# The last row tile's sum and its VectorE work in two halves of 128 columns

## The edit

Tile ten's sum is formed as two groups of 11 matmuls, each over 128 of the 256 columns, in two PSUM banks (columns 0 to 127 in bank 3, columns 128 to 255 in bank 5). VectorE reads each half, applies the slope, adds the residual and takes the statistics of 128 columns as soon as that half is there. The output of tile nine stands between the two halves. One aggregation joins the two halves' statistics, and the rest (variance, power, final scaling, store) is as before. A small buffer holds the statistics of the halves.

```diff
--- before.py
+++ after.py
@@ -137,6 +137,7 @@
         coef = sb("coef", [P, T])
         nhalf = sb("nhalf", [P, 1])
         stats = sb("stats", [P, 4, 6])
+        halfstats = sb("halfstats", [P, KD, 6])
         mv = sb("mv", [P, 4, 2])
         veps = sb("veps", [P, 4, 1])
         rstd = sb("rstd", [P, 4, 1])
@@ -1260,10 +1261,33 @@
                 if s - 1 in FIN5:
                     finish_out(FIN5[s - 1])
             norm_n(READY5)
-            for i in range(len(FIN4) + len(READ5), T):
+            for i in range(len(FIN4) + len(READ5), T - 1):
                 read_n(i)
                 norm_n(i)
                 finish_out(i - 1)
+
+            def end_half(m):
+
+                r, i, g = kk(T - 1), T - 1, G - 1
+                n, c0, c1 = i - tiles(g)[0], m * P, (m + 1) * P
+                v = vbuf[0:r, i % 4, c0:c1]
+                dve.wait_ge(x1n_ready.sem, T)
+                dve.wait_ge(sum_done.sem, NC + T + m)
+                nc.vector.scalar_tensor_tensor(out=v, in0=psum[0:r, NB3[(i + m) % 3], c0:c1], scalar=rden[0:r, g, n:n + 1],
+                                               in1=x1n(i)[0:r, c0:c1], op0=ALU.mult, op1=ALU.add).then_inc(gat_read.sem, 1)
+                dve.wait_ge(gat_read.sem, NC + T + m)
+                own.link(nc.vector.scalar_tensor_tensor(out=v, in0=v, scalar=SLOPE, in1=v, op0=ALU.mult, op1=ALU.max))
+                own.link(nc.vector.tensor_tensor(v, v, x_all[0:r, i, c0:c1], ALU.add))
+                own.link(nc.vector.bn_stats(halfstats[0:r, m, :], v))
+
+            end_half(0)
+            finish_out(T - 2)
+            end_half(1)
+            r = kk(T - 1)
+            nc.vector.memset(idle[:, :], 0.0)
+            own.link(nc.vector.bn_aggr(mv[0:r, (T - 1) % 4, :], halfstats[0:r, :, :]))
+            nc.vector.tensor_scalar(veps[0:r, (T - 1) % 4, :], mv[0:r, (T - 1) % 4, 1:2], LN_EPS, None, ALU.add)\
+                .then_inc(NG.var_ready.sem, 1)
             finish_out(T - 1)
 
         @block.tensor
@@ -1779,8 +1803,21 @@
             sum_n(CROSS, 0, 8)
             den(5)
             sum_n(CROSS, 8, T)
-            for i in range(CROSS + 1, T):
+            for i in range(CROSS + 1, T - 1):
                 sum_n(i, 0, T)
+
+            def sum_half(m):
+
+                r, n = kk(T - 1), T - 1 - tiles(G - 1)[0]
+                pe.wait_ge(gat_read.sem, NC + T - 3 + m)
+                for j in range(T):
+                    q = kk(j)
+                    last = nc.tensor.matmul(psum[0:r, NB3[(T - 1 + m) % 3], m * P:(m + 1) * P], buf(G - 1)[0:q, j, n * P:n * P + r],
+                                            Wh[1][0:q, j, m * P:(m + 1) * P], start=(j == 0), stop=(j == T - 1))
+                last.then_inc(sum_done.sem, 1)
+
+            sum_half(0)
+            sum_half(1)
 
 
 # ---- launch: one core; inputs and outputs as the reference has them ----
```

## The program it belongs to

```python
def _L3_gnn_ref(inputs, adj, W_stack):
    def _gat_layer(x, W, adj):
        proj = x @ W
        Wh, Ws = jnp.split(proj, 2, axis=-1)
        scores = Wh @ Ws.T
        a = jax.nn.softmax(scores, axis=-1) * adj
        out = a @ Wh
        out = out + x
        return jax.nn.leaky_relu(out, NEG_SLOPE)
    x = inputs
    for l in range(W_stack.shape[0]):
        x = _gat_layer(x, W_stack[l], adj)
    return x
...
    x = _layernorm(x + _L3_gnn_ref(x, adj, L3_gnn_W_stack), axis=-1)
```

## Where the time went without the edit

| | us |
|---|---|
| median of three runs | 473.91 |
| the profiled execution's own time | 474.03 |
| its span in the profile | 472.2 |
| TensorE busy (matmuls) | 461.6 (98%) |
| TensorE busy (weight loads) | 302.9 (64%) |
| VectorE busy | 373.1 (79%) |
| ScalarE busy | 231.3 (49%) |
| GpSimd busy | 189.2 (40%) |

### Profiler output for the unedited kernel

One profiled execution on the slowest core, in us unless ns is written; L12 is line 12 of the kernel. 1 busy time (PEld: TensorE's weight loads), 2 busy tenths in 40 slices (PEclk: granted clock), 3 DMA queues, 4 the chain that ended last, 5 costly groups with the idle time before them and its releaser, 6 DMA issues.

```text
span 472.2 us, 5614 instructions
## 1 busy us (share of the span) xinstructions
PE 461.6 (98%) x1838; PEld 302.9 (64%) x1838; DVE 373.1 (79%) x830; ACT 231.3 (49%) x408; POOL 189.2 (40%) x186
## 2 busy tenths in 40 slices
PE   8999999999999999999999999999999999999993
PEld 7999755545555588787544444554557546778882
DVE  4688799999998689858137746999955697899984
ACT  6979529991888543333434532442333475342200
POOL 1444665631425036954001541452440073456641
PEclk9999999999999999999999999999999999999999
DMA  8856310001359100000000000000000000000001
GB/s 304 279 177 184 128 36 0 1 1 59 117 185 202 32 0 1 0 1 1 0 1 0 0 1 1 1 0 0 1 1 1 0 1 1 0 20 16 22 24 40
DMA packets 16500, 21.73 MB, mean 46 GB/s; under 512 B 9328, under 2 KB 13060, under 8 KB 16472
## 3 DMA queue, kind: packets, MB, share of 16 engines
q1 hardware_dynamic: 14648, 19.28, 13.2%
q10 hardware_dynamic: 1360, 1.31, 0.8%
q0 software_dynamic: 464, 0.79, 0.7%
HBM read 19.99 MB, written 1.39 MB: 45 GB/s over the span
## 4 chain that ended last, share of the span: by engine, by line
PE 75%; DVE 18%; issue 4%; DMA 1%; POOL 1%; ACT 0%; SPq 0%; POOLq 0%; DVEq 0%
PE psum L1590 16%; PE psum L1433 11%; PE psum L1394 11%; PE psum L1690 8%; PE psum L1375 6%; PE psum L1627 6%; PE psum L1570 3%; DVE ST L1082 3%; PE psum L1302 3%; PE psum L1542 2%; PE psum L1456 2%; PE psum L1661 2%; DVE rm L1031 2%; PE psum L1484 2%; DVE stats L782 1%
## 5 line engine op out<-in xcount | busy, mean ns | idle before, releaser
L1590 PE MATMUL psum<-QT,xT 128*128 128x512 f32 (+3 forms) x264 | 108.0, 542 | 0.0
L459 POOL TENSOR_TENSOR es<-es,ST 128x512 f32<-128x512 f32 (+3 forms) x60 | 75.9, 1265 | 55.2 <-ACT ST L658 53.5
L653 ACT ACTIVATE ST<-psum 128x512 f32<-128x512 f32 (+3 forms) x66 | 36.1, 546 | 91.6 <-DVE rm L1031 81.8
L1590 PEld LDWEIGHTS psum<-QT,xT 128*128 128x128 f32 (+1 forms) x264 | 48.2, 186 | 42.5 <-issue 35.9
L1031 DVE TENSOR_TENSOR rm<-psum,rm 128x512 f32<-128x512 f32 (+3 forms) x60 | 37.4, 623 | 40.6 <-PE psum L1590 40.4
L1690 PE MATMUL psum<-Wh,ST 128*128 128x256 f32 (+3 forms) x242 | 55.1, 380 | 0.0
L1627 PE MATMUL psum<-ST,Wh 128*128 128x512 f32 (+3 forms) x132 | 54.4, 543 | 0.6 <-DVE ST L1082 0.6
L386 POOL TENSOR_TENSOR rstd<-veps,nhalf 128x1 f32<-128x1 f32 (+1 forms) x44 | 29.2, 664 | 64.0 <-DVE veps L785 64.0
L414 POOL TENSOR_TENSOR esumb<-esumb,eb 128x1354 f32<-128x1354 f32 (+1 forms) x10 | 34.5, 3450 | 46.3 <-ACT eb L560 46.3
L1433 PE MATMUL psum<-eb,x_all 128*128 128x512 f32 (+3 forms) x132 | 51.9, 542 | 0.0
L1394 PE MATMUL psum<-adjT,x_all 128*128 128x512 f32 (+3 forms) x132 | 50.1, 542 | 0.0
(11 more groups left out here) (176 smaller groups left out, 775.0 us busy)
## 6 DMA issues: line engine op xcount, KB each, us to landing
adj_rows<-in_adj_dram SPq DMA_DIRECT2D x10, 677.0 KB, 5.5
rows<-in_adj_dram SPq DMA_DIRECT2D x10, 677.0 KB, 4.0
out_dram<-xs SPq DMA_DIRECT2D x10, 128.0 KB, 1.7
W<-in_L_gnn_W_stack_dram SPq DMA_DIRECT2D x2, 512.0 KB, 5.3
W3B<-in_L_gnn_W_stack_dram SPq DMA_DIRECT2D x8, 128.0 KB, 3.7
x_all<-in_x_dram ACTq DMA_DIRECT2D x3, 256.0 KB, 4.8
x_all<-in_x_dram SPq DMA_DIRECT2D x2, 256.0 KB, 5.2
adj_rows<-in_adj_dram SPq DMA_DIRECT2D x1, 338.5 KB
```

The lines of the kernel that those rows point to most:

```text
L459: nc.gpsimd.tensor_tensor(es[0:r, g % 2, 0:w], es[0:r, g % 2, 0:w], buf(g)[0:r, j, 0:w], ALU.add)\
L1590: last = nc.tensor.matmul(psum[0:r, SB[n % 3], 0:w], xT[l][:, k, j * P:j * P + r], QT[:, k, c0:c1], start=(k == 0), stop=(k == KD - 1))
```

## On the chip

New time over old: 0.9979, so close to no change.

The changed kernel takes 472.88 us (median of nine runs, 472.34 to 473.18) against 473.91 us before (nine runs, 473.34 to 474.13). The ratio is 0.9979, with a 95% interval of 0.997 to 0.9987: faster by about 1.0 us, 0.6 to 1.4 by the interval. A second comparison of the same two kernels gave 472.87 against 473.69 us, ratio 0.9984 (0.9975 to 0.9992).

The account below looks back on a forecast made before the run. TensorE was taken to bound the last tiles, then a serial chain behind tile ten's sum to set the end. Terms -0.56 + 0.03 + 0.15 = -0.38 us gave 473.5 us, range 473.0 to 474.2.

Parts of the forecast that it names:

- The halved operations: Tile ten's read and three operations behind it over 128 columns: 0.56 us less for four, 0.03 us back for aggregation.
- the first half's work and tile nine's output fit into VectorE's wait: First half's four operations and tile nine's output end near 464.9, ahead of tile ten's second half.
- TensorE's extra work: Tile ten's sum as 44 weight loads and matmuls, each streaming half as long: 0.1 us more, taken as 0.15.
- way to be slower: Tile ten's 145 ns loads not hidden behind 108 ns matmuls: 6.4 us, 1.6 us more, about 475.0 us; slower 0.09.
- the nearer row: TensorE's 22 transposes of 128 columns, with a load each, in 2.56 us, near 0.11 us apart; 44 are 4.84 us.
- Tile nine's output "saves nothing": Tile nine's scaling moves ahead from a place where it ran beside GpSimd, so it was claimed to save nothing.
- the three terms: Halved operations with aggregation (-0.56 + 0.03 us), TensorE's extra work (+0.15 us), and tile nine's moved scaling (saves nothing).

## Afterwards

### Why the gain was larger than forecast

**Main cause.** The change made the kernel faster (472.88 against 473.91 us, ratio 0.9979, 0.997 to 0.9987) because it shortens the serial tail behind the last matmul. From tile nine's read to the start of the last output the kernel before needs 7.86 us and the changed one 7.28 us (7.29 us in a second profile): 0.58 us of the measured 1.03 us are shown by this. The largest part is VectorE's: from the last read to the variance instruction it went from 2.10 to 1.59 us, as the four operations there run over 128 columns (0.29 us each, 0.35 us for the read) instead of 256 (0.42 and 0.48 us), and the first half's four run while TensorE still sums.

**The halved operations: right.** Forecast were 0.56 us less for four operations and 0.03 us more for aggregating twelve numbers, together 0.53 us; measured are 0.51 us. The aggregation took 0.20 us against 0.17. The forecast also said that the first half's work and tile nine's output fit into VectorE's wait. They did: the output ended at 464.33, and VectorE then waited 0.53 us for the second half's sum.

**TensorE's extra work: right in kind, too high.** The forecast added 0.15 us for 44 loads and matmuls instead of 22; the interval between tile nine's read and the last read grew from 4.75 to 4.81 us, by 0.06. The 44 matmuls took 4.97 us from the first's start to the last's end; less the 0.27 us of one, that is 4.70 us for 43 steps, 0.109 us each. The forecast's way to be slower, 475.0 us, was that the load of 74 columns, which lasts 145 ns, isn't hidden behind the matmuls. It was hidden: 44 loads one after another at that length would be 6.4 us, and the trace shows 44 in 4.95 us. Here the nearer row should have been trusted: 22 transposes in 2.56 us, less one's length, already gave 0.109 us.

**Tile nine's output "saves nothing": wrong.** This is the step that failed. The forecast put the move of tile nine's scaling at 0 us, because the scaling had run beside GpSimd. It did run beside GpSimd, and that is why it cost: before, it started at 467.37, the power at 467.51, and the power took 0.67 us; with the scaling away it takes 0.54 us. The move alone, with the sum whole, brought the power to 0.55 us and the stretch from the last read to the last output from 3.11 to 2.98 us. The halves with the scaling put back behind the last statistics had 0.67 us again, and 2.60 us from the last read to the last output against the changed kernel's 2.47. So 0.13 us of the gain are this step. It could have been read ahead of the change. In the kernel before, this power ran beside no output scaling, though beside a read of VectorE that started at 454.53 and took 0.48 us:

```profile
454.67 0.55 POOL L386 TENSOR_TENSOR rstd<-veps,nhalf 128x1 f32<-128x1 f32 x1 [2.67 <-DVE veps L785]
```

and the next one beside one:

```profile
456.73 0.41 DVE L1180 TENSOR_SCALAR xs<-vbuf,mv,rstd 128x256 f32<-128x256 f32 x1
456.88 0.67 POOL L386 TENSOR_TENSOR rstd<-veps,nhalf 128x1 f32<-128x1 f32 x1 [1.67 <-DVE veps L785]
```

The Trainium skill, page "SBUF — State Buffer", section "Who interferes with whom", says that VectorE and GpSimd share a pair of SBUF ports, which is locked for a whole instruction, and counts the tensor-scalar form among those of VectorE that can take it. By that rule the power, issued 0.14 us behind the scaling, waits for it. The trace agrees in kind, 0.12 to 0.13 us longer in each case, though the scaling ran on for 0.27 us behind the power's start, so not all of the overlap was lost. The runs show that the scaling makes the power longer; that the ports are the way is not shown by them. That the scaling was in such a mode is not seen in its length, 0.41 us against 0.42 us for other operations of 256 columns.

**The sum.** With 0.51 + 0.13 - 0.06 = 0.58 us in place of 0.38 us the forecast would have been 473.3 us, a gain of 0.12%, and still inside its range of 473.0 to 474.2 us. So the three terms don't explain why the median fell below the range.

**The range: too narrow below, cause open.** The measured median differs from the one before by 1.03 us, 0.45 us more than the stretch, and the forecast had no term and too little room for it. What makes it up is not shown. In the profiled executions the difference lies ahead of tile nine's read, in code that is the same in both kernels: 0.38 us in the first pair, mostly from the first 18 us, where the input's arrival took 5.46 us against 5.82. Over seven profiles of kernels whose code up to there is the same, this lead over the kernel before varied from -0.09 to +0.69 us.

Two candidates were tried. Allocating the new buffer alone, which moves the addresses, gave ratios of 0.9997 (0.9988 to 1.0005) and 0.9998 (0.9989 to 1.0007), and medians 0.32 and 0.11 us lower: no effect clear of noise, but one of 0.1 to 0.3 us isn't excluded. Both its profiles had tile nine's read early (459.98 and 459.74 us against 460.43), while the halves with the scaling put back, which have the buffer too, had it at 460.52. The change without the buffer gave 0.9982 (0.9973 to 0.9991), 0.72 us by the medians, so most of the gain doesn't need the addresses.

The other candidate is scatter. The kernel before alone had medians of 473.91, 473.81 and 473.69 us in three comparisons. The three comparisons of kernels with the halves and the moved scaling (the last one without the buffer) gave ratios of 0.9979, 0.9984 and 0.9982, and 0.58 us would be 0.9988: inside two of the intervals and just outside the first. But all three differences of medians, 1.03, 0.82 and 0.72 us, lie above 0.58 us, where pure scatter should fall on both sides. A further gain of 0.1 to 0.5 us ahead of tile nine's read, by a way that the profiles don't show, is therefore not excluded.

### What to carry to other kernels

Where the last operation's work is a serial chain behind one sum, split it so that only the last part's length stands behind the last matmul, and price each halved operation by a short one in the trace (here 0.13 us saved for each, four of them). For TensorE take the step from start to start in a row of short matmuls, not the length of a load. A step that runs "in the shadow" of another engine on the critical chain isn't free until two rows show that engine at the same length with and without it. At differences of half a microsecond compare stretches between the same two events, which repeat to 0.01 us here, and expect the whole time to scatter by as much as the effect: a range for it must leave room for that on both sides of the sum.

### What the runs showed of the hardware

- In the last stage GpSimd's power of one column took 0.54 to 0.55 us with VectorE's output scaling away and 0.66 to 0.67 us with it beside; moving the scaling alone turned one into the other.
- Where a VectorE operation with two inputs in SBUF overlapped a GpSimd subtraction of 256 columns, either VectorE's took 0.96 us and GpSimd's 1.24, or 0.42 and 1.57: the same code went one way in one execution and the other way in another, and the lead over the kernel before stepped by 0.3 us there.
- Float32 matmuls of 128 moving columns with a load of 74 columns each followed one another every 0.109 us, though each load lasts 145 ns: halving the moving columns cost 0.06 us over a sum of 4.75 us.
- VectorE's slope and addition on 74 partitions took 0.29 us for 128 columns and 0.42 us for 256, and 0.42 us for 256 columns on 128 partitions too. A line through the two, an estimate, gives 0.13 us for each 128 columns and 0.16 us whatever the size; the variance instruction of one column took 0.15 us.
